# Two edits of a graph kernel: one counting pass per lookup column, and PSUM copies of small operands in the last stage

**Profile.** How to read it: one execution, slowest core, us unless ns; L and a number is a source line. 1 busy time by engine, 2 the same in 40 slices (tenths; PEclk the granted TensorE clock), 3 DMA queues, 4 the chain that set the end, 5 groups by cost and what they waited for, 6 DMA issues and landing times.

```text
span 1314.9 us, 11956 instructions
## 1 busy us (share of the span) xinstructions
PE 541.9 (41%) x2429; PEld 398.4 (30%) x2429; DVE 804.5 (61%) x2057; ACT 308.3 (23%) x572; POOL 960.7 (73%) x994
## 2 busy tenths in 40 slices
PE   1476555555655556223332212223320567445500
PEld 0243333232333323222222212222220457344500
DVE  6786656666666665777777766777764464443420
ACT  0142222222222222222222212222222222111100
POOL 6777777777777774477777766777777777777775
PEclk9997767777776777666666656665665555555555
DMA  1210111111111110122222222212211000000000
GB/s 30 52 14 13 20 21 20 21 20 21 20 21 20 20 20 20 46 86 87 87 87 87 80 56 76 71 48 70 72 44 44 13 12 11 11 11 11 11 11 8
DMA packets 44282, 49.05 MB, mean 37 GB/s; under 512 B 20937, under 2 KB 40912, under 8 KB 44240
## 3 DMA queue, kind: packets, MB, share of 16 engines
q0 software_dynamic: 31488, 15.74, 8.0%
q1 hardware_dynamic: 12592, 32.82, 6.9%
q10 hardware_dynamic: 160, 0.10, 0.0%
HBM read 26.52 MB, written 22.52 MB: 37 GB/s over the span
## 4 chain that ended last, share of the span: by engine, by line
POOL 65%; issue 24%; PE 3%; DMA 3%; DVE 3%; ACT 0%; POOLq 0%; DVEq 0%; ACTq 0%
POOL x_ring L466 29%; POOL y_ring L466 24%; POOL out_dram L542 12%; DMA y_ring<-y_by_slot,si_ring 2%; PE bank L742 2%; DVE sc_in L1234 1%; PE bank L732 1%; DMA x_ring<-in_x_dram,si_ring 0%; DVE sc_out L1151 0%; DMA y_by_slot<-j_y,j_i 0%; PE bank L676 0%; DVE corr L1213 0%; DVE corr L1523 0%; DVE st L1218 0%; DVE st L1210 0%
## 5 line engine op out<-in xcount | busy, mean ns | idle before, releaser
L466 POOL DMA_INDIRECT y_ring<-y_by_slot,si_ring x392 | 370.7, 946 | 127.3 <-issue 125.4
L542 POOL DMA_INDIRECT out_dram<-o_ring,di_ring x196 | 199.1, 1016 | 61.1 <-issue 60.7
L466 POOL DMA_INDIRECT x_ring<-in_x_dram,di_ring x196 | 193.7, 988 | 60.6 <-issue 60.6
L466 POOL DMA_INDIRECT x_ring<-in_x_dram,si_ring x196 | 191.7, 978 | 59.7 <-issue 59.4
L1137 DVE TENSOR_SCALAR_CACHE_REDUCE hits<-bank,src 128x196 f32<-128x196 f32 x196 | 82.1, 419 | 153.4 <-PE bank L589 147.2
L696 PE MATMUL bank<-ident,x1d 128*128 128x128 f32 x196 | 42.2, 369 | 258.1 <-DVE x1d L1221 258.1
L696 PEld LDWEIGHTS bank<-ident,x1d 128*128 128x128 f32 x196 | 33.7, 195 | 261.3 <-issue 245.5
L742 PE MATMUL bank<-wf,ZT 128*128 128x32 f32 x392 | 87.9, 392 | 28.8 <-ACT ZT L973 28.8
L742 PEld LDWEIGHTS bank<-wf,ZT 128*128 128x128 f32 x392 | 88.1, 332 | 34.3 <-ACT ZT L973 34.3
L598 PE MATMUL bank<-ident,x_ring 128*128 128x128 f32 x98 | 26.8, 418 | 138.5 <-DMA x_ring<-in_x_dram,si_ring 134.5
L1139 DVE TENSOR_SCALAR_CACHE_REDUCE hits<-bank,src 128x196 f32<-128x196 f32 x196 | 81.9, 418 | 0.0
(11 more groups left out here) (240 smaller groups left out, 1330.9 us busy)
## 6 DMA issues: line engine op xcount, KB each, us to landing
xin<-in_x_dram SPq DMA_DIRECT2D x13, 960.0 KB
out_dram<-od SPq DMA_DIRECT2D x13, 960.0 KB
y_by_slot<-T SPq DMA_DIRECT2D x28, 224.0 KB, 2.0
y_ring<-y_by_slot,si_ring POOLq DMA_INDIRECT x392, 2.4
x_ring<-in_x_dram,di_ring POOLq DMA_INDIRECT x196, 2.4
x_ring<-in_x_dram,si_ring POOLq DMA_INDIRECT x196, 2.4
out_dram<-o_ring,di_ring POOLq DMA_INDIRECT x196, 2.1
brow<-in_L_gnn_b_dram SPq DMA_DIRECT2D x1, 192.0 KB
```

The costliest lines, as they stand in the source:

```text
L466: nc.gpsimd.indirect_dma_start(out=ring, out_offset=None, in_=table, in_offset=bass.IndirectOffsetOnAxis(ap=idx[:, s, k:k + 1], axis=0)).t ...
L542: nc.gpsimd.indirect_dma_start(out=out[:, :], out_offset=bass.IndirectOffsetOnAxis(ap=di_ring[:, s, k:k + 1], axis=0), in_=o_ring[:, s, k, ...
```

**Old kernel.**

| | before |
|---|---|
| median of 3 runs | 1317.05 us |
| the profiled execution | 1316.75 us, span 1314.9 us |
| granted TensorE clock, mean | 0.651 |
| GpSimd (POOL) busy | 960.7 us, 73% |
| VectorE (DVE) busy | 804.5 us, 61% |
| TensorE (PE) busy | 541.9 us, 41% |
| ScalarE (ACT) busy | 308.3 us, 23% |
| chain of waits: POOL / issue | 65% / 24% of the span |
| the 392 counting passes (L1137, L1139) | 164.0 us busy |

**Reference program.**

```python
# layer 0: a message for each edge, averaged at its destination
msg = concatenate([x[dst], x[src] - x[dst]])           # 64 wide
h = relu(relu(relu(msg @ W1 + b1) @ W2 + b2) @ W3 + b3)
m = h @ W4 + b4
s = segment_sum(m, dst); cnt = segment_sum(1, dst)
x = layernorm(x + s / maximum(cnt, 1))
# layer 1: two propagation steps
deg = segment_sum(edge_weight, dst); dinv = where(deg > 0, rsqrt(deg), 0)
w_hat = -dinv[dst] * edge_weight * dinv[src]
prop = lambda v: segment_sum(w_hat * v[src], dst)
Tx1 = prop(x); Tx2 = 2 * prop(Tx1) - x
x = layernorm(x + relu(x @ W[0] + Tx1 @ W[1] + Tx2 @ W[2] + b))
```

**Patch.** The lookup made two passes over each column of 196 destinations in PSUM: one counted those less than or equal to the source, one counted those equal to it. Now destinations that are not the last of their run are made zero ahead of time (`last`, `last_up`), so that at most one of the 196 can equal the source, and one pass, (destination == source) x place with a running sum, gives its place, or zero where there is none. `place` holds 1 to 196. The second part copies `joint`, `ndinv` and `n2dinv` into PSUM ahead of the last stage, and puts that stage's sums and reciprocal roots in PSUM.

```diff
+        joint_ps = bank[0][:, 0:T]
+        nd_ps = bank[0][:, T:2 * T]
+        n2d_ps = nd2_ps
+        f_sum_ps = bank[2][:, 0:C]
+        f_rstd_ps = bank[2][:, C:2 * C]
...
-            link(dve.tensor_scalar(tmp[:, :], dst_up[:, :], 1.0, None, ALU.add))
+            dve.tensor_scalar(row_up[:, 0:T], dst_up[:, :], 1.0, None, ALU.add)
+            dve.tensor_tensor_scan(place[:, :], ones[:, 0:T], ones[:, 0:T], 0.0, ALU.mult, ALU.add)
+            link(dve.tensor_scalar(row_up[:, T:T + 1], dst_x[:, 1:2], 1.0, None, ALU.add))
+            dve.tensor_tensor(last_up[:, :], row_up[:, 0:T], row_up[:, 1:T + 1], ALU.not_equal)
+            link(dve.tensor_tensor(last[:, :], dst1[:, 1:T + 1], dst1[:, 2:T + 2], ALU.not_equal))
+            dve.tensor_tensor(last_up[:, :], last_up[:, :], row_up[:, 0:T], ALU.mult)
+            link(dve.tensor_tensor(d_diff[:, :], last[:, :], dst1[:, 1:T + 1], ALU.mult))
...
-            link(dve.tensor_tensor(d_diff[:, :], dst1[:, 1:T + 1], tmp[:, :], ALU.subtract))
+            link(dve.tensor_tensor(d_diff[:, :], d_diff[:, :], last_up[:, :], ALU.subtract))
...
-                    dve.tensor_scalar(hits[:, 2 * j, :], dq_ps[:, j * T:(j + 1) * T], src4[:, bass.ds(t, 1)], 0.0,
-                                      ALU.is_le, ALU.add, accum_out=below[:, bass.ds(t, 1)])
-                    ins = dve.tensor_scalar(hits[:, 2 * j + 1, :], dq_ps[:, j * T:(j + 1) * T], src4[:, bass.ds(t, 1)], 0.0,
-                                            ALU.is_equal, ALU.add, accum_out=same[:, bass.ds(t, 1)])
+                    ins = dve.scalar_tensor_tensor(out=hits[:, j, :], in0=dq_ps[:, j * T:(j + 1) * T],
+                                                   scalar=src4[:, bass.ds(t, 1)], in1=place[:, :], op0=ALU.is_equal,
+                                                   op1=ALU.mult, accum_out=below[:, bass.ds(t, 1)])
...
-            at.link(dve.tensor_scalar(tmp[:, :], same[:, :], 0.0, None, ALU.is_gt))
+            at.link(dve.tensor_scalar(tmp[:, :], below[:, :], 0.0, None, ALU.is_gt))
...
-                at.done(dve.tensor_tensor(Z[s][:, :, D:2 * D], S[:, cols, :], over_f(ndinv[:, cols], C), ALU.mult))
-                dve.tensor_tensor(Z[s][:, :, 2 * D:3 * D], T1[:, cols, :], over_f(n2dinv[:, cols], C),
+                at.done(dve.tensor_tensor(Z[s][:, :, D:2 * D], S[:, cols, :], over_f(nd_ps[:, cols], C), ALU.mult))
+                dve.tensor_tensor(Z[s][:, :, 2 * D:3 * D], T1[:, cols, :], over_f(n2d_ps[:, cols], C),
...
-                at.done(dve.tensor_tensor(picked[0], S[:, cols, :], over_f(joint[:, cols], C), ALU.mult))
-                at.link(dve.tensor_tensor(picked[1], T1[:, cols, :], over_f(joint[:, cols], C), ALU.mult))
+                at.done(dve.tensor_tensor(picked[0], S[:, cols, :], over_f(joint_ps[:, cols], C), ALU.mult))
+                at.link(dve.tensor_tensor(picked[1], T1[:, cols, :], over_f(joint_ps[:, cols], C), ALU.mult))
...
-                norm_sum(at, cr, st[:, 6, :], C)
-                centre(cr, cr, st[:, 6, :], C).then_inc(v_fxc, 1)
+                norm_sum(at, cr, f_sum_ps, C)
+                centre(cr, cr, f_sum_ps, C).then_inc(v_fxc, 1)
...
-                invert(at, st[:, 7, :], st[:, 7, :], C)
+                invert(at, f_rstd_ps, st[:, 7, :], C)
...
-                scaled(o_ring[:, s, :, :], cr, st[:, 7, :], C).then_inc(v_o, 1)
+                scaled(o_ring[:, s, :, :], cr, f_rstd_ps, C).then_inc(v_o, 1)
...
+            at.done(dve.tensor_copy(joint_ps, joint[:, :]))
+            at.done(dve.tensor_copy(nd_ps, ndinv[:, :]))
+            at.link(dve.tensor_copy(n2d_ps, n2dinv[:, :]))
             z_rows(at, 0, 0)
```

More of the change, by code:

```diff
@@ L104, in build @@
         below = sb("below", [P, T])
-        same = sb("same", [P, T])
+        row_up = sb("row_up", [P, T + 1])
+        last_up = sb("last_up", [P, T])
+        place = sb("place", [P, T])
         tmp = sb("tmp", [P, T])
-        hits = sb("hits", [P, 4, T])
+        hits = sb("hits", [P, 2, T])
         ones = sb("ones", [P, T])
@@ L1066, in _ @@
                                      op0=ALU.mult, op1=ALU.subtract)
-            dve.tensor_tensor(cont[:, :], dst1[:, 0:T], dst1[:, 1:T + 1], ALU.is_equal)
-            link(dve.tensor_tensor(last[:, :], dst1[:, 1:T + 1], dst1[:, 2:T + 2], ALU.not_equal))
+            link(dve.tensor_tensor(cont[:, :], dst1[:, 0:T], dst1[:, 1:T + 1], ALU.is_equal))
             dve.tensor_tensor_scan(pre[:, :], cont[:, :], zeros[:, :], 1.0, ALU.mult, ALU.add)
```

**Effect.** The edit saved 0.68% of the run time.

The changed kernel took 1307.99 us (median of 6 runs, 1306.21 to 1309.34); beside it the kernel before took 1316.88 us (1315.82 to 1317.82). The ratio is 0.9932, with a 95% interval of 0.9919 to 0.9944: 0.7% faster. The profiled execution spans 1306.4 us against 1314.9 us.

What follows compares the result with a forecast made beforehand. GpSimd was taken to bound the kernel through its indirect DMAs and issue gaps. Counting and longer preparation counted 0 us, PSUM homes in the last stage a 6 us gain, giving 1311 us, range 1304 to 1317.

Steps and rivals of the forecast that it cites:

- GpSimd bounds the kernel: Whole kernel: GpSimd's indirect DMAs are 65% of the chain of waits, issue gaps 24%; a shorter VectorE pass alone earns nothing.
- 98 us of VectorE time: First-stage counting: 196 passes of 419 ns and their accumulator reads go, some 98 us of VectorE time.
- The main cause: Last-stage scatters: six large passes per chunk lose their second SBUF operand; 196 x 34 ns = 6.7 us, taken as 6.
- The counting change: First-stage lookup: VectorE's first counting pass idles 153 us, mostly for TensorE, so fewer passes are worth 0 us.
- some microseconds either way: First-stage gathers: shorter counting shifts the remaining two-operand passes against them, moving the time some microseconds, direction left open.
- The strongest way to the other side: First stage: 196 new passes with SBUF table `place` delay gathers 40 ns each, 8 us more, about 1319 us; no separate chance.
- The copies into PSUM: Ahead of the last stage: three copies, about 1 us, fall into VectorE's wait for the last gathers.

**Why the prediction was right, and where it was off.**

**GpSimd bounds the kernel, and VectorE's time by itself is worth nothing.** Right. VectorE's busy time fell by 65 us and the time by 8.9. With the counting change alone the kernel took 1314.6 us against 1315.68, ratio 0.9990 (0.9981 to 1.0000), and VectorE's wait for TensorE took up what was freed. The size was off: it was said that 98 us of VectorE time go, from 419 ns and an 83 ns accumulator read for each pass. Passes overlap; in the timeline they follow each other at 0.34 us, and 196 x 0.34 = 67 us is close to the 65 us measured.

**The main cause: last-stage scatters no longer wait for passes that read two SBUF operands.** The prediction took 6 us for this, and 6.5 us it was in the trace (scatters 199.1 us before, 192.6 us after, the longest 1447 ns before and 1010 ns after). With the PSUM part alone the kernel took 1309.59 us against 1315.68, with the same 192.6 us of scatters. That it is the place of the operand was shown by adding four useless passes for each chunk: with both inputs in SBUF the scatters took 5.3 us more, with one in PSUM nothing more. This agrees with the Trainium skill, page "SBUF — State Buffer", section "Who interferes with whom", by which a VectorE instruction with two SBUF inputs contends with a GpSimd instruction that reads SBUF, and one with at most one SBUF input, outside the two-port modes, doesn't.

**The counting change was put at nothing, and it was worth about 1 us in ten runs of it alone; in the profiled execution of the whole change the first stage gave 2 us.** This step missed by that much, and with the 0.5 us that the scatters gave beyond the 6 it is why 1308 came out and not 1311. That the first stage might move the time was named, "some microseconds either way", but not the direction, so that it came out as a gain is luck. The size isn't firm either: the two parts measured alone gave 6.1 and 1.1 us, 7.2 in all, against 8.9 together, and the runs of the changed kernel spread over 3 us (1306.21 to 1309.34). What the first stage's gathers took beyond their median length was 15.4 us before and 12.6 us after. Its source is shown by the timeline: in every kernel that was run, from 60 us on, each gather that is longer by 0.1 us or more begins inside a pass that reads two SBUF operands, nearly all of them passes of the message sum and the norm. (In the preparation, before that, passes of other kinds do it too, by 0.42 us at the most in the kernel before.) Of the changed kernel, start us, us, instruction:

```profile
208.06 0.42 DVE L1149 SCALAR_TENSOR_TENSOR hits<-bank,src,place 128x196 f32<-128x196 f32 x1 [5.94 <-PE bank L596]
208.28 0.94 POOL L473 DMA_INDIRECT x_ring<-in_x_dram,si_ring  x1 [0.31 <-issue]
...
210.13 1.16 DVE L1162 TENSOR_TENSOR_SCAN sc_out<-mk,sc_in 128x480 f32<-128x480 f32 x1
210.78 1.26 POOL L473 DMA_INDIRECT x_ring<-in_x_dram,si_ring  x1 [0.30 <-issue]
```

The gather behind the new counting pass takes its 0.94 us; the one that begins inside the scan takes 1.26. Those passes are the same in both kernels. What differs is where they fall. The clearest case is the 0.90 us pass that reads the scan's result, here in the kernel before and then in the changed one:

```profile
215.42 0.90 DVE L1317 TENSOR_TENSOR corr<-sc_out,rcnt 128x448 f32<-128x448 f32 x1
215.49 1.60 POOL L466 DMA_INDIRECT x_ring<-in_x_dram,di_ring  x1 [0.30 <-issue]
```

```profile
212.34 0.94 POOL L473 DMA_INDIRECT x_ring<-in_x_dram,di_ring  x1 [0.30 <-issue]
212.82 0.90 DVE L1328 TENSOR_TENSOR corr<-sc_out,rcnt 128x448 f32<-128x448 f32 x1
213.59 0.94 POOL L473 DMA_INDIRECT x_ring<-in_x_dram,si_ring  x1 [0.30 <-issue]
```

This is no chance meeting. A gather that the scan delays is let go by the scan's end, so in every kernel the gather behind it begins 1.05 to 1.06 us after that end. With one counting pass for each column the 0.90 us pass begins 1.53 to 1.55 us after it, that is 0.48 to 0.49 us behind a gather's start, and it reaches 0.14 us into the next one, too little to delay it; so it was in the ten middle chunks of the changed kernel and of the three others with its first stage, and the pass cost 0.0 us in each of the four. With two counting passes it begins 2.23 to 2.24 us after the scan's end, or 2.60 to 2.62 us. At 2.24 us a gather is long every time, by 0.40 to 0.67 us: this happened in five of ten middle chunks of the kernel before (3.3 us in all the stage), and in all ten when the changed kernel got an idle second counting pass for each column again (6.4 us). Other passes move the other way: at the centring pass (`X<-st,corr`) the gathers lost 0.2 us in the kernel before and 2.6 us in the changed one. So the sum is made of several such meetings, 9.8 to 13.9 us in the five kernels with one counting pass and 15.4 to 22.0 us in the three with two, and no run shows that fewer counting passes must lower it.

**The feared cost of the new pass's SBUF table did not come.** The strongest way to the other side was that `place` delays gathers, 8 us. The pass has its other operand in PSUM: 58 gathers of the changed kernel had such a pass running 0.1 us after their start; one of them is longer, by 0.04 us, and there a pass with two SBUF inputs was still running at its start.

**The copies into PSUM cost nothing** that shows: the first scatter began as far ahead (2.0 us) as the first gather of `y1` had (2.1 us). What was not foreseen is that 0.8 us of the first stage's gain went back in the edge network of the last chunk: four matmuls took 2.08 us at a granted clock of 0.65, partly at the lower level of 1.2 GHz, and 1.29 us at 1.00 in the kernel before.

**What to carry to other kernels.**

Where GpSimd's indirect DMAs bound a kernel, look at the difference between their mean and their median: it is time that VectorE takes from them, here 39 ns on 392 gathers and 34 ns on 196 scatters. Give each long two-input pass that runs beside them one operand in PSUM, the small broadcast one, where the copy is cheap; it gained 6.5 us for about 1 us of copies off the path. Taking away passes that have a single SBUF input gave little, and gave it only by shifting the others (about 1 us for 65 us of VectorE time); among those with two, the long ones come first, since their cost grows about with the square of their length.

**What the runs showed of the hardware.**

The delay has a simple form. Set each stretched gather or scatter against the two-SBUF pass that runs at its start: if the pass began at least 0.05 us earlier, the DMA is longer by the time from its own start to the pass's end, less about 0.13 us for the 0.62 us passes, 0.17 us for the 0.90 us one that reads the scan's result, and 0.19 us for the scan. The scatter at 1120.24 us of the kernel before (1.31 us, floor 0.98) met a pass that ended at 1120.70: 0.46 - 0.13 = 0.33, as measured. The gather at 210.78 us above met a scan that ended at 211.29: 0.51 - 0.19 = 0.32, as measured. A pass that begins less than about 0.04 us ahead of the DMA, or with it or later, costs the DMA nothing; those just ahead are themselves up to 0.08 us longer (0.70 in place of 0.62), those with it or later up to 0.04 us.

From this an estimate for passes that fall anywhere: a pass of L us beside DMAs every G us costs (L - c)² / 2G on average, where c is that deduction and 0.05 us. Last stage, 74 passes of 0.62 us beside the scatters, G = 1.29: 5.6 us, measured 6.5. First stage, in each of the 13 chunks beside gathers six of 0.62, one of 0.90 and one scan of 1.16 us, G = 1.245: 12.9 us; in the kernel before these passes took 12.8 of the 15.4 us (the rest is the preparation, and 1.4 us of one long pass at the end of the stage). The cost grows about with the square of a pass's length: one scan (0.34 us by the estimate) costs as much as four short passes (0.08 us each). The estimate is for places that don't repeat, and here they do: with the second counting pass put back, the scan and the 0.90 us pass took 12.5 us where the estimate has 6.8, and in the changed kernel they took 3.5. A delayed DMA falls into step with the pass that delayed it, so that a bad or a good place for the next long pass is met again and again.

The Trainium skill, page "SBUF — State Buffer", section "SBUF: two separate sides", says that whoever starts first has the shared pair of ports for its whole instruction and the other fully blocks. For VectorE first, the runs agree: the DMA waits until the pass ends. For GpSimd first they don't: passes of 0.62 us that began within a DMA of 0.98 us took 0.61 to 0.66 us, so its hold on them is far shorter than the instruction.
